# Second layer norm folded into the keys of the cross-attention, and an epsilon added by a second small sum

## The chip, the core and the metric

The kernel runs on one core of a Trainium2 chip. Time is device microseconds (us) of one execution. A core has five engines with a queue each: PE (TensorE, matmuls), DVE (VectorE), ACT (ScalarE), POOL (GpSimd) and SP (SyncE, here DMA issue alone). An engine works through its queue in order; engines wait for each other on semaphores.

## The reference

A decoder layer on `x` of shape (2, 2048, 512): linear attention with rotary embedding, a cross-attention in which 77 context rows score local windows of the layer-normed stream, and an int8-quantised product. Cut to its frame:

```python
def _layernorm(x, axis=-1, eps=1e-05):
    m = jnp.mean(x, axis=axis, keepdims=True)
    v = jnp.var(x, axis=axis, keepdims=True)
    return (x - m) / jnp.sqrt(v + eps)

# linear attention, 16 heads of 32
num = jnp.einsum('bhed,bhld->bhle', vk, q)
attn = num[..., :-1] / (num[..., -1:] + 1e-6)
...
# cross-attention: c_t is the layer-normed stream, q the context
hid = jnp.tanh(jnp.einsum('btc,pc->btp', c_t, W_p))
p_t = Sq * jax.nn.sigmoid(jnp.einsum('btp,op->bto', hid, V_p))
scores = jnp.einsum('btwq,cq,btc->btw', qw, W_a, c_t)
a_t = jax.nn.softmax(scores, axis=-1) * gauss
...
x = x + _L0_attn_ref(_layernorm(x, axis=-1), Wq, Wk, Wv, Wo)
x = x + _L0_xattn_ref(ctx, _layernorm(x, axis=-1), W_a, W_p, V_p)
x = x + _L0_ffn_ref(_layernorm(x, axis=-1), rhs)
```

## The kernel before, in words

The 4096 rows of the stream are 32 tiles of 128 rows (NT = 32, 16 a batch). Every engine has its own hand-written queue: a function `a_step` for stage A and `b_step` for stage B, called for i = -2, -1, 0, ...; the code's order is the engine's order. There is no scheduler. Within a step i the engines work on tiles of different age: the tile in work is i less a lag that the condition `has(i, lag)` names.

Stage A (the first half of the time) normalises a tile, forms keys and queries by split-precision products (`product`, line 881), rotates them (DVE multiplies, lines 620 and 621; POOL adds and subtracts, lines 331 and 333) and sums up key-value products. DVE's lines 695 and 700 make the low part of the keys and add up the keys; line 706 writes the queries. While stage A runs, the keys of the cross-attention are formed once: `gw` holds for each batch and each 128-row chunk the 100 columns of W_p (the tanh part) beside 82 columns of W_a times the context.

Stage B is a software pipeline of 32 tiles. In step i:

- POOL: `prod` of tile i+1 (line 359), the second norm's scale of tile i-3 (lines 322 and 324), the third norm's scale of tile i-7 (the same two lines), then three passes over 512 columns: `y9` (375), `qn` (377), `yo` (385).
- DVE: a reciprocal of the attention's denominators (760), the third norm's mean and variance (612), the second norm's bias (608), the low part of the queries (596), the denominators' sum (776), `att` (783), x1 (788), the third norm's bias (608), the tanh part's sum (800), the second norm's statistics (602), x2 (807), a maximum (812), the window's first comparison (822), small ones (826, 612), the epsilon on the denominators (832), a reciprocal (837), the window's second comparison (840), the scores (849), the third norm's statistics (602) and the scores' maximum (855).
- ACT: the exponentials (517, 531), the second norm itself (399 into `cn`), tanh (541), the third norm (399 into `wv_s`), quantisation (582, 524) and copies out of PSUM.
- PE: P1, four transposes of `qn` (1029); P2, the output product (881); P4, the keys' product `gw` (1055); P7, P6, P5 (1065, 1074, 1082); P3, transposes of `cn` (1090); P8, the int8 product (1100).

Line numbers are those of the kernel before, with which the profile's lines begin.

Of the kernel before, what the change touches and what calls it, by code (L numbers as in the profile page):

```python
# [21 lines left out]
P = 128  # L22
# [8 lines left out]
HEADS = 16  # L31
# [6 lines left out]
def decoder_kernel(nc, x, ctx_nat, ctx_T, wq, wk, wv, wo, wa_T, wp_T, v_p, rhs_T, rope, positions,  # L38
# [18 lines left out]
    with ExitStack() as ctx:  # L57
# [6 lines left out]
        def sem(name):  # L64
# [35 lines left out]

        st = sb("st", [P, 3, 2, 6], F32)
        sm_ = sb("sm_", [P, 2, 16], F32)
# [12 lines left out]
        kr, qr, acc = F[:, 6], F[:, 7], F[:, 8]  # L115
        prod, qn, cn, cT, small = F[:, 0], F[:, 1:3], F[:, 3:5], F[:, 5:7], F[:, 7:9]

# [36 lines left out]
            ksum_mm ksb_set y_out_a y_out_d kvt_mm kvt_set M_mm mh_set ml_set  # L154
            G_mm g_out wp_out
# [3 lines left out]
            bn2_done stats2 eps2 rstd2 norm2_set normed2  # L159
            P3_done cT_set P4_done hid_set z_set tz_set p_set n1_set n_set s_set mx_set  # L160
            e_set sq_set g_set rs_set a_set P5_done aT_set P6_done x2_set
# [146 lines left out]
        def _(pool):  # L308
# [3 lines left out]
            pool.memset(consts[:, 2:3], 0.0).then_inc(s["const_set"], 1)  # L312
            pool.wait_ge(s["const_set"], 4)

            def norm_scale(n, t, slot, reader, read):

                v = st[:, n - 1, slot]
# [18 lines left out]
            def a_step(bb, i, slot):  # L336
                if has(i, -2):
                    norm_scale(1, i + 2, slot, "normed1", i + 1)
                if has(i, 0):

                    pool.wait_ge(s["xh_set"], i + 1)
                    if some(i - 1):
                        pool.wait_ge(s["Y_done"], i - 1)
                    pool.tensor_tensor(xl[:, slot, :], xn[:, slot, :], f32(xh[:, slot, :]), ALU.subtract)\
                        .then_inc(s["xl_set"], 1)
                    rope_add(i, kT1, kT2, kr, "kmul", "kadd1", "kadd", "ksum_set", i)
                    rope_add(i, qT1, qT2, qr, "qmul", "qadd1", "qadd", "q_set", i)

            def b_step(bb, i, slot):
# [11 lines left out]
                if has(i, 3):  # L361
                    norm_scale(2, i - 3, 1 - slot, "normed2", i - 4)
                if has(i, 0):
# [4 lines left out]
                if has(i, 7):  # L368
                    norm_scale(3, i - 7, 1 - slot, "normed3", i - 8)
                if has(i, 9):  # L370
# [21 lines left out]
        def _(act):  # L392
# [3 lines left out]
            def norm(n, t, slot, dst, src):  # L396
                v = st[:, n - 1, slot]
# [111 lines left out]
            def b_step(bb, i, slot):  # L509
# [61 lines left out]
                if has(i, 7):  # L571
                    act.wait_ge(s["P8_done"], i - 6)
                    if some(i - 7):
                        act.wait_ge(s["y9_set"], i - 7)
                    act.activation(y8, psF[:, :], ACT.Copy, scale=st[:, 2, 1 - slot, 2:3])\  # L575
                        .then_inc(s["y8_set"], 1)
                if has(i, 6):

                    act.wait_ge(s["inv_set"], i - 5)
                    if some(i - 6):  # L580
                        act.wait_ge(s["nq_set"], i - 6)
                    act.activation(u3, c3, ACT.Copy, scale=st[:, 2, slot, 1:2], bias=ROUND)\
                        .then_inc(s["u_set"], 1)
# [10 lines left out]
        def _(dve):  # L594
# [9 lines left out]
            def norm_bias(n, t, slot):  # L604

                v = st[:, n - 1, slot]
                dve.wait_ge(s[f"rstd{n}"], t + 1)
# [3 lines left out]
            def aggregate(n, t, slot):  # L611
                dve.bn_aggr(st[:, n - 1, slot, 0:2], [bn1, bn2, bn3][n - 1][:, :])\  # L612
                    .then_inc(s[f"stats{n}"], 1)
# [38 lines left out]
            def a_step(bb, i, slot):  # L652
# [63 lines left out]
            def y_out(n):  # L716
# [31 lines left out]
            def b_step(bb, i, slot):  # L748
                den_h = den[:, 0, 0:HEADS].rearrange("p (c n) -> p c n", c=DC)
                if has(i, 7):  # L750
# [22 lines left out]
                if has(i, -1):  # L773

                    dve.wait_ge(s["prod_set"], i + 2)
                    dve.tensor_reduce(den_h, prod.rearrange("p (c h n i) -> p c n h i", c=DC, h=2, n=HG),
                                      AX_XY, ALU.add).then_inc(s["den_g"], 1)
# [31 lines left out]
                if has(i, 7):  # L809

                    dve.wait_ge(s["normed3"], i - 6)
                    dve.tensor_reduce(st[:, 2, 1 - slot, 0:1], c3, AX_X, ALU.max, apply_absolute_value=True)\
                        .then_inc(s["amax_set"], 1)
                if has(i, 2):

                    dve.wait_ge(s["bn2_done"], i - 1)
                    if some(i - 3):
                        dve.wait_ge(s["normed2"], i - 3)
                if has(i, 4):
# [4 lines left out]
                if has(i, 7):  # L824
                    dve.wait_ge(s["amax_set"], i - 6)
                    dve.tensor_scalar(st[:, 2, 1 - slot, 2:3], st[:, 2, 1 - slot, 0:1], 1e-12, 1.0 / INT8_MAX, ALU.max, ALU.mult)\
                        .then_inc(s["sc_set"], 1)
                if has(i, 2):
                    aggregate(2, i - 2, slot)
                if has(i, -1):  # L830
                    dve.wait_ge(s["den_g"], i + 2)
                    dve.tensor_scalar(den[:, 2, :].rearrange("p (c h n) -> p c h n", c=DC, h=2),  # L832
                                      den_h.unsqueeze(2).broadcast_to([P, DC, 2, HG]), 1e-6, None, ALU.add)\
                        .then_inc(s["den_e"], 1)
                if has(i, 7):
# [36 lines left out]
        def _(pe):  # L872
# [18 lines left out]
            def a_step(bb, i, slot):  # L891
# [65 lines left out]
            def context_keys(q):  # L957
# [61 lines left out]
            def b_step(bb, i, slot):  # L1019
# [138 lines left out]
```

## Time and profile before

| | |
|---|---|
| median of 3 runs | 581.3 us (581.24 to 581.4) |
| the profiled execution | 581.13 us, of it 579.3 us span from first to last instruction |
| busy over the span | PE 547.2 us (94%), DVE 460.2 (79%), POOL 381.9 (66%), ACT 284.3 (49%) |
| stage A | 0 to about 309 us, PE back to back |
| stage B | about 309 to 528 us for its 32 steps, then a tail to 579 us in which the pipeline drains |

A timeline line gives start (us from the span's start), duration (us), engine, source line, operation, output tile <- input tiles, shapes and a count where equal neighbours are merged; the bracket at the end is idle time in front of it and what ended that. Instructions on an engine overlap a little in the records: the next one starts about 0.08 us ahead of the end of the last, so the distance of two starts is what an instruction costs its engine.

### The profile page before, as it was taken

Reading aid. Unit: us, or ns where it says so; the run is one execution under the profiler, and the core shown is the slowest. Engines: PE = TensorE matmul, PEld = TensorE weight load, DVE = VectorE, ACT = ScalarE, POOL = GpSimd, SP = SyncE. Lnnn points to the kernel's source line nnn. Section 1 sums busy time; section 2 is a strip of 40 time slices with the busy share of each in tenths; the row PEclk is TensorE's granted clock in tenths of the full one; section 3 lists DMA queues with packets and bytes.
Section 4 is the critical chain, followed back from the end, with each engine's and each line's share of the span. In section 5 each row is a group of like instructions: output and inputs, shape, how many; then the busy total and the mean of one; then the engine's idle time right before and its main releaser. Section 6 shows DMA issues by size and latency. Waiting matters only on the chain.

```text
span 579.3 us, 9252 instructions
## 1 busy us (share of the span) xinstructions
PE 547.2 (94%) x2653; PEld 419.6 (72%) x2668; DVE 460.2 (79%) x1152; ACT 284.3 (49%) x646; POOL 381.9 (66%) x488
## 2 busy tenths in 40 slices
PE   4899999999999999999998999999999999999853
PEld 3688888888878888888876787776766676667511
DVE  5877777776877677777766799999999999999760
ACT  5222222221263122222222468888777778879963
POOL 1666666665565476666655566888888888887655
PEclk9999999999999999999999999999999999999965
DMA  6610110115010101101100111222222121222111
GB/s 225 215 38 19 37 38 19 37 46 194 19 38 19 36 19 37 37 18 38 26 12 0 44 49 37 74 74 74 74 74 74 58 69 59 74 72 93 38 55 54
DMA packets 19597, 33.50 MB, mean 58 GB/s; under 512 B 3513, under 2 KB 3897, under 8 KB 19547
## 3 DMA queue, kind: packets, MB, share of 16 engines
q1 hardware_dynamic: 19547, 32.91, 18.0%
q8 instruction: 22, 0.36, 0.2%
q14 instruction: 28, 0.23, 0.1%
HBM read 24.51 MB, written 8.39 MB: 57 GB/s over the span
## 4 chain that ended last, share of the span: by engine, by line
PE 67%; DVE 17%; issue 7%; POOL 6%; ACT 2%; POOLq 0%; DVEq 0%; DMA 0%; SPq 0%; ACTq 0%
PE bank L881 50%; PE bank L1055 3%; PE bank L920 2%; DVE den L832 2%; DVE bn L602 2%; PE bank L1074 2%; PE bank L1100 2%; DVE q_x L807 2%; POOL st L324 2%; DVE q_x L788 2%; PE bank L1029 1%; PE bank L1005 1%; PE bank L1090 1%; POOL wv_s L375 1%; DVE F L822 1%
## 5 line engine op out<-in xcount | busy, mean ns | idle before, releaser
L881 PE MATMUL bank<-wkh,R 128*128 128x512 f32 x384 | 132.0, 405 | 1.5 <-DVE R L596 1.4
L881 PE MATMUL bank<-wqh,R 128*128 128x512 f32 x384 | 132.9, 407 | 0.0
L322 POOL TENSOR_TENSOR st<-st,consts 128x1 f32<-128x1 f32 x96 | 19.5, 203 | 118.7 <-DVE st L612 118.7
L881 PE MATMUL bank<-R 128*128 128x512 f32 x384 | 94.0, 393 | 0.0
L331 POOL TENSOR_TENSOR F<-F 128x256 f32<-128x256 f32 x64 | 58.9, 920 | 51.0 <-DVE F L621 50.9
L881 PEld LDWEIGHTS bank<-wkh,R 128*128 128x128 f32 x384 | 73.3, 191 | 19.1 <-DVE R L596 1.8
L620 DVE TENSOR_TENSOR F<-bank,rope_s 128x512 f32<-128x512 f32 x64 | 44.1, 689 | 50.7 <-PE bank L881 50.7
L881 PEld LDWEIGHTS bank<-R 128*128 128x128 f32 x384 | 72.0, 188 | 16.8 <-issue 1.0
L881 PEld LDWEIGHTS bank<-wqh,R 128*128 128x128 f32 x384 | 72.5, 189 | 15.4
L881 PE MATMUL bank<-wkl,R 128*128 128x512 f32 x192 | 76.9, 400 | 0.0
L881 PE MATMUL bank<-wql,R 128*128 128x512 f32 x192 | 75.7, 394 | 0.0
L394 ACT ACTIVATE R<-bank 128x512 fp32r<-128x512 f32 x64 | 37.9, 592 | 66.7 <-PE bank L920 60.7
L399 ACT ACTIVATE F<-xin,st 128x512 f32<-128x512 f32 x32 | 26.2, 819 | 86.8 <-DVE st L608 86.8
L333 POOL TENSOR_TENSOR F<-F 128x256 f32<-128x256 f32 x64 | 61.3, 958 | 0.0
L324 POOL TENSOR_TENSOR st<-st,consts 128x1 f32<-128x1 f32 x96 | 53.2, 554 | 7.5
L423 ACT ACTIVATE R<-F 128x512 fp32r<-128x512 f32 x32 | 20.3, 635 | 72.4 <-POOL F L333 72.4
L596 DVE TENSOR_TENSOR R<-bank,R 128x512 fp32r<-128x512 f32 x64 | 43.7, 683 | 5.8 <-ACT R L394 5.6
L1055 PE MATMUL bank<-gw,F 128*128 128x182 f32 x256 | 45.9, 321 | 2.3 <-DVE F L849 2.3
L1055 PEld LDWEIGHTS bank<-gw,F 128*128 128x128 f32 x256 | 40.1, 189 | 8.4 <-issue 7.4
L602 DVE BATCH_NORM_STATS2 bn<-q_x 128x6 f32<-128x512 f32 x64 | 44.1, 689 | 0.1
L621 DVE TENSOR_TENSOR F<-bank,rope_s 128x512 f32<-128x512 f32 x64 | 43.6, 681 | 0.0
L375 POOL TENSOR_TENSOR wv_s<-wv_s,rsb 128x512 f32<-128x512 f32 x32 | 40.7, 1272 | 4.2 <-ACT wv_s L575 4.2
(103 smaller groups left out, 1105.1 us busy)
## 6 DMA issues: line engine op xcount, KB each, us to landing
xin<-in_x SPq DMA_DIRECT2D x64, 256.0 KB, 2.7
out<-yo SPq DMA_DIRECT2D x32, 256.0 KB, 2.0
q_x<-in_wk SPq DMA_DIRECT2D x4, 256.0 KB, 3.9
q_x<-in_wq SPq DMA_DIRECT2D x4, 256.0 KB, 5.9
q_x<-in_rhs_T SPq DMA_DIRECT2D x1, 1024.0 KB, 5.8
q_x<-in_wa_T SPq DMA_DIRECT2D x1, 1024.0 KB, 8.1
wv_s<-in_wv SPq DMA_DIRECT2D x1, 1024.0 KB, 5.6
wo_s<-in_wo SPq DMA_DIRECT2D x1, 1024.0 KB, 7.6
```

Of the source, the lines that this page charges most:

```text
L324: pool.tensor_tensor(v[:, 3:4], v[:, 2:3], consts[:, 1:2], ALU.pow).then_inc(s[f"rstd{n}"], 1)
L331: pool.tensor_tensor(halves(r)[:, :, 0, :], halves(t1)[:, :, 0, :], halves(t2)[:, :, 1, :], ALU.subtract).then_inc(s[add1], 1)
L333: pool.tensor_tensor(halves(r)[:, :, 1, :], halves(t2)[:, :, 0, :], halves(t1)[:, :, 1, :], ALU.add).then_inc(s[add], 1)
L375: pool.tensor_tensor(y9, y8, rsb[:, :], ALU.mult).then_inc(s["y9_set"], 1)
L394: act.activation(dst, src, ACT.Copy).then_inc(s[name], 1)
L399: act.activation(dst, src, ACT.Identity, bias=v[:, 5:6], scale=v[:, 3:4])\
L596: dve.tensor_tensor(dst, src, f32(hi), ALU.subtract).then_inc(s[name], 1)
L602: dve.bn_stats([bn1, bn2, bn3][n - 1][:, :], src).then_inc(s[f"bn{n}_done"], 1)
L620: dve.tensor_tensor(heads(t1), heads(ps[:, :]), over_heads(at(rope_s[:, 0], t - batch(bb, t) * T)), ALU.mult)
L621: dve.tensor_tensor(heads(t2), heads(ps[:, :]), over_heads(at(rope_s[:, 1], t - batch(bb, t) * T)), ALU.mult)\
L881: last = pe.matmul(ps, a(c), m(c), start=opens and c == 0 and k == 0, stop=closes and c == n - 1 and k == 2)
L1055: last = pe.matmul(psS[:, 0:GW], cT[:, 1 - slot, c * P:(c + 1) * P], gw[:, batch(bb, i - 3), c, :], start=c == 0, stop=c == DC - 1)
```

## The change

The second norm's result `cn` is no longer formed. A normed tile is (x - mean) times a scale for each row. The mean is taken out of the keys instead: from every column of `gw` its mean over the 512 rows is subtracted once, at the end of stage A, so that a product of the raw x1 with it gives what centred rows would give. The scale, one number for each row of a tile, then goes into the activations that read the product: it is the `scale` operand of tanh and of the softmax's exp. The exp's bias, the negative maximum, has to be scaled too, which a new DVE instruction on one column does (`nb_set`). In each step of stage B this takes away the bias on DVE and the normalising activation on ACT, and P3 transposes x1 itself. The statistics get four slots in place of two, since the scale is read later.

Apart from that, the 1e-6 on the denominators is no longer added by a `tensor_scalar` with a broadcast input: a buffer holds each of the 16 sums beside a constant 1e-6, and a `tensor_reduce` over such pairs writes the 32 denominators.

```diff
+            pool.memset(den[:, 0, 0:2 * HEADS].rearrange("p (g e) -> p g e", e=2)[:, :, 1], 1e-6)\
+                .then_inc(s["const_set"], 1)
...
-                    norm_scale(2, i - 3, 1 - slot, "normed2", i - 4)
+                    norm_scale(2, i - 3, 1 - slot, "e_set", i - 6)
...
-                    act.wait_ge(s["mx_set"], i - 3)
+                    act.wait_ge(s["nb_set"], i - 3)
...
-                                   bias=sm_[:, slot, 4:5], accum_out=sm_[:, slot, 5:6]).then_inc(s["e_set"], 1)
-                if has(i, 2):
-                    if some(i - 3):
-                        act.wait_ge(s["P3_done"], i - 3)
-                    norm(2, i - 2, slot, cn[:, slot, :], at(q_x, i - 2))
+                                   bias=sm_[:, slot, 7:8], scale=st[:, 1, (i - 4) % 4, 3:4],
+                                   accum_out=sm_[:, slot, 5:6]).then_inc(s["e_set"], 1)
...
-                    act.activation(hid, psS[:, 0:PH], ACT.Tanh).then_inc(s["hid_set"], 1)
+                    act.wait_ge(s["rstd2"], i - 2)
+                    act.activation(hid, psS[:, 0:PH], ACT.Tanh, scale=st[:, 1, (i - 3) % 4, 3:4]).then_inc(s["hid_set"], 1)
...
+                if now == NT - 2:
+                    center_keys()
...
+            def center_keys():
+
+                dve.wait_ge(s["gc_mm"], B)
+                for n in range(B):
+                    dve.scalar_tensor_tensor(gw[:, n], psX[:, n * GW:(n + 1) * GW].unsqueeze(1).broadcast_to([P, DC, GW]),
+                                             -1.0 / D, gw[:, n], ALU.mult, ALU.add).then_inc(s["gc_set"], 1)
...
-                if has(i, 3):
-                    norm_bias(2, i - 3, 1 - slot)
...
-                    dve.tensor_scalar(den[:, 2, :].rearrange("p (c h n) -> p c h n", c=DC, h=2),
-                                      den_h.unsqueeze(2).broadcast_to([P, DC, 2, HG]), 1e-6, None, ALU.add)\
+                    dve.tensor_reduce(den[:, 2, :].rearrange("p (c h n) -> p c h n", c=DC, h=2),
+                                      den_e.unsqueeze(2).broadcast_to([P, DC, 2, HG, 2]), AX_X, ALU.add)\
                         .then_inc(s["den_e"], 1)
...
+                    dve.wait_ge(s["mx_set"], i - 3)
+                    dve.wait_ge(s["rstd2"], i - 3)
+                    dve.tensor_scalar(sm_[:, slot, 7:8], sm_[:, slot, 4:5], st[:, 1, (i - 4) % 4, 3:4], None, ALU.mult)\
+                        .then_inc(s["nb_set"], 1)
...
+                if now == NT - 2:
+                    key_sums()
...
-                    pe.wait_ge(s["kvt_set"], 1)
+                    pe.wait_ge(s["gc_set"], B)
...
+            def key_sums():
+
+                pe.wait_ge(s["kvt_set"], 1)
+                pe.wait_ge(s["wp_out"], B)
+                for n in range(B):
+                    for c in range(DC):
+                        last = pe.matmul(psX[:, n * GW:(n + 1) * GW], ones[:, :], gw[:, n, c, :],
+                                         start=c == 0, stop=c == DC - 1)
+                    last.then_inc(s["gc_mm"], 1)
...
-                    pe.wait_ge(s["normed2"], i - 1)
+                    pe.wait_ge(s["x1_set"], i - 1)
...
-                        last = pe.transpose(psCT[:, c * P:(c + 1) * P], cn[:, slot, c * P:(c + 1) * P],
+                        last = pe.transpose(psCT[:, c * P:(c + 1) * P], q_x[:, i - 2, c * P:(c + 1) * P],
```

Three places show how the queues stand before and after. The first is DVE in a step of stage B, from the window's first comparison to the start of the next step; brackets name the semaphores that an instruction waits for. Before:

```order
L822 TENSOR_SCALAR F<-pos_s,sm_ 128x81 [waits p_set,normed2,bn2_done]
L826 TENSOR_SCALAR st<-st 128x1 [waits amax_set]
L612 BN_AGGR st<-bn 128x2
L832 TENSOR_SCALAR den<-den 128x32 [waits den_g]
L837 RECIPROCAL st<-st 128x1 [waits sc_set]
L840 SCALAR_TENSOR_TENSOR F<-pos_s,sm_,F 128x81 [waits n1_set]
L849 SCALAR_TENSOR_TENSOR F<-F,bank 128x81 [waits n_set,stats3,x2_set]
L602 BN_STATS bn<-q_x 128x6
L855 TENSOR_REDUCE sm_<-F 128x1 [waits s_set]
L760 RECIPROCAL den<-den 128x32 [waits den_e,qn_set,y8_set,bn3_done]
L612 BN_AGGR st<-bn 128x2
L608 TENSOR_SCALAR st<-st 128x1 [waits rstd2]
```

DVE at the same place after the change, where the old lines 822, 832, 840, 849, 855 and 760 have the numbers 829, 839, 847, 856, 862 and 769:

```order
L829 TENSOR_SCALAR F<-pos_s,sm_ 128x81 [waits p_set,e_set,bn2_done]
L833 TENSOR_SCALAR st<-st 128x1 [waits amax_set]
L612 BN_AGGR st<-bn 128x2
L839 TENSOR_REDUCE den<-den 128x32 [waits den_g]
L844 RECIPROCAL st<-st 128x1 [waits sc_set]
L847 SCALAR_TENSOR_TENSOR F<-pos_s,sm_,F 128x81 [waits n1_set]
L856 SCALAR_TENSOR_TENSOR F<-F,bank 128x81 [waits n_set,stats3,x2_set]
L602 BN_STATS bn<-q_x 128x6
L862 TENSOR_REDUCE sm_<-F 128x1 [waits s_set]
L866 TENSOR_SCALAR sm_<-sm_,st 128x1 [waits rstd2,mx_set]
L769 RECIPROCAL den<-den 128x32 [waits den_e,qn_set,y8_set,bn3_done]
L612 BN_AGGR st<-bn 128x2
```

The epsilon is a reduction now, line 866 is new between the maximum and the next step's reciprocal, and the bias (608, waiting for rstd2) behind the aggregate is gone.

The second place is PE at the end of stage A, after the query product of tile 30. After the change, with the key sums (eight matmuls) ahead of the key-value sum:

```order
L892 MATMUL bank<-wqh,R 128x512
L989 MATMUL bank<-gw,ones 128x182 [waits wp_out,kvt_set]
L989 MATMUL bank<-gw,ones 128x182 x7
L892 MATMUL bank<-R 128x512 [waits xl_set,kl_set]
L892 MATMUL bank<-R 128x512 x11
```

Before, the key-value sum followed the product at once; nothing else in this part of the queue has moved.

The third place is DVE at the end of stage A, between the queries of tile 30 and the start of tile 31, as a piece of the difference:

```order
 L700 SCALAR_TENSOR_TENSOR F<-F 128x512 [waits acc_zero,ksum_set]
 L706 TENSOR_SCALAR q_x<-F 128x512 [waits qadd]
+L731 SCALAR_TENSOR_TENSOR gw<-bank,gw 128x728 [waits gc_mm]
+L731 SCALAR_TENSOR_TENSOR gw<-bank,gw 128x728
 L664 CAST R<-F 128x512 [waits Y_done,normed1]
 L620 TENSOR_TENSOR F<-bank,rope_s 128x512 [waits kadd,K_done]
```

The two centring instructions stand ahead of tile 31's cast and rotation.

## Rows read from the trace of the kernel before

**Rows 1.** Busy time of each engine in three steps of stage B.

```profile
core 0: us, PE busy (x) PEld busy (x) DVE busy (x) ACT busy (x) POOL busy (x), PEclk, DMA share, GB/s
...
384.00:407.00 23.00, 22.84 (x119) 15.74 (x118) 22.47 (x71) 18.61 (x49) 18.98 (x25) 1.00 0.21 70
```

**Rows 2.** Timeline of PE: the transposes that open steps 10, 11 and 31.

```profile
370.00 0.60 PE L1029 MATMUL bank<-id_s,F 128*128 128x128 f32 x4
377.04 0.65 PE L1029 MATMUL bank<-id_s,F 128*128 128x128 f32 x4
...
527.56 0.60 PE L1029 MATMUL bank<-id_s,F 128*128 128x128 f32 x4
```

**Rows 3.** Timeline of POOL, stage B, one step from `prod` to the next.

```profile
400.78 1.29 POOL L359 TENSOR_TENSOR F<-q_x,ksb 128x512 f32<-128x512 f32 x1
...
404.04 0.19 POOL L322 TENSOR_TENSOR st<-st,consts 128x1 f32<-128x1 f32 x1 [1.19 <-DVE st L612]
...
404.82 1.28 POOL L375 TENSOR_TENSOR wv_s<-wv_s,rsb 128x512 f32<-128x512 f32 x1
...
408.31 1.30 POOL L359 TENSOR_TENSOR F<-q_x,ksb 128x512 f32<-128x512 f32 x1
```

**Rows 4.** Timeline of DVE in the same step.

```profile
400.62 0.26 DVE L822 TENSOR_SCALAR F<-pos_s,sm_ 128x81 f32<-128x81 f32 x1
...
400.95 1.17 DVE L832 TENSOR_SCALAR den<-den 128x32 f32<-128x32 f32 x1
...
402.11 0.28 DVE L840 SCALAR_TENSOR_TENSOR F<-pos_s,sm_,F 128x81 f32<-128x81 f32 x1
402.53 0.24 DVE L849 SCALAR_TENSOR_TENSOR F<-F,bank 128x81 f32<-128x81 f32 x1
...
403.29 0.22 DVE L855 TENSOR_REDUCE sm_<-F 128x1 f32<-128x81 f32 x1
403.42 0.34 DVE L760 RECIPROCAL den<-den 128x32 f32<-128x32 f32 x1
403.68 0.12 DVE L612 BATCH_NORM_AGGREGATE st<-bn 128x2 f32<-128x6 f32 x1
403.72 0.18 DVE L608 TENSOR_SCALAR st<-st 128x1 f32<-128x1 f32 x1
403.82 0.68 DVE L596 TENSOR_TENSOR R<-bank,R 128x512 fp32r<-128x512 f32 x1
...
404.56 0.67 DVE L776 TENSOR_REDUCE den<-F 128x16 f32<-128x512 f32 x1
```

**Rows 5.** Timeline of DVE, line 832 in steps 8 and 9.

```profile
356.80 0.15 DVE L832 TENSOR_SCALAR den<-den 128x32 f32<-128x32 f32 x1
...
363.33 1.13 DVE L832 TENSOR_SCALAR den<-den 128x32 f32<-128x32 f32 x1
```

**Rows 6.** Timelines of DVE and POOL in a step of stage A.

```profile
223.53 0.68 DVE L695 SCALAR_TENSOR_TENSOR R<-F,R 128x512 fp32r<-128x512 f32 x1
224.13 1.23 DVE L700 SCALAR_TENSOR_TENSOR F<-F 128x512 f32<-128x512 f32 x1
...
223.69 1.12 POOL L331 TENSOR_TENSOR F<-F 128x256 f32<-128x256 f32 x1 [1.26 <-DVE F L621]
224.78 1.18 POOL L333 TENSOR_TENSOR F<-F 128x256 f32<-128x256 f32 x1
```

**Rows 7.** Timelines of DVE and POOL in stage B's last step.

```profile
527.55 0.70 DVE L822 TENSOR_SCALAR F<-pos_s,sm_ 128x81 f32<-128x81 f32 x1
...
526.90 1.29 POOL L385 TENSOR_TENSOR yo<-q_x,wv_s 128x512 f32<-128x512 f32 x1
```

**Rows 8.** Chain of waits: one P4. Timeline of DVE: end of stage A.

```profile
330.61 1.24 PE bank L1055 x8
...
298.17 0.69 DVE L620 TENSOR_TENSOR F<-bank,rope_s 128x512 f32<-128x512 f32 x1 [1.12 <-PE bank L881]
```

**Rows 9.** Timeline of DVE: an instruction that waits for the one ahead of it.

```profile
147.41 2.28 DVE L638 TENSOR_REDUCE sm_<-q_x 128x4 f32<-128x2048 f32 x1
149.72 0.17 DVE L641 TENSOR_SCALAR sm_<-sm_ 128x4 f32<-128x4 f32 x1
```

More of the change, by code:

```diff
@@ L99, in decoder_kernel @@
         bn3 = sb("bn3", [P, 6], F32)
-        st = sb("st", [P, 3, 2, 6], F32)
+        st = sb("st", [P, 3, 4, 6], F32)
         sm_ = sb("sm_", [P, 2, 16], F32)
@@ L115, in decoder_kernel @@
         kr, qr, acc = F[:, 6], F[:, 7], F[:, 8]
-        prod, qn, cn, cT, small = F[:, 0], F[:, 1:3], F[:, 3:5], F[:, 5:7], F[:, 7:9]
+        prod, qn, cT, small = F[:, 0], F[:, 1:3], F[:, 5:7], F[:, 7:9]
         c3, u3, y8, y9 = (wv_s[:, n, :] for n in range(4))
@@ L154, in decoder_kernel @@
             ksum_mm ksb_set y_out_a y_out_d kvt_mm kvt_set M_mm mh_set ml_set
-            G_mm g_out wp_out
+            G_mm g_out wp_out gc_mm gc_set
             r_amax r_sc r_scl r_inv r_u r_q rT_mm rq_set rdiag rsb_mm rsb_set
@@ L158, in decoder_kernel @@
             P1_done qTh_set qTl_set P2_done x1_set
-            bn2_done stats2 eps2 rstd2 norm2_set normed2
-            P3_done cT_set P4_done hid_set z_set tz_set p_set n1_set n_set s_set mx_set
+            bn2_done stats2 eps2 rstd2
+            P3_done cT_set P4_done hid_set z_set tz_set p_set n1_set n_set s_set mx_set nb_set
             e_set sq_set g_set rs_set a_set P5_done aT_set P6_done x2_set
@@ L312, in _ @@
             pool.memset(consts[:, 2:3], 0.0).then_inc(s["const_set"], 1)
-            pool.wait_ge(s["const_set"], 4)
+            pool.memset(den[:, 0, 0:2 * HEADS].rearrange("p (g e) -> p g e", e=2)[:, :, 1], 1e-6)\
+                .then_inc(s["const_set"], 1)
+            pool.wait_ge(s["const_set"], 5)
             def norm_scale(n, t, slot, reader, read):
-                v = st[:, n - 1, slot]
+                v = st[:, n - 1, t % 4]
                 pool.wait_ge(s[f"stats{n}"], t + 1)
@@ L337, in a_step @@
                 if has(i, -2):
-                    norm_scale(1, i + 2, slot, "normed1", i + 1)
+                    norm_scale(1, i + 2, slot, "normed1", i - 1)
                 if has(i, 0):
@@ L368, in b_step @@
                 if has(i, 7):
-                    norm_scale(3, i - 7, 1 - slot, "normed3", i - 8)
+                    norm_scale(3, i - 7, 1 - slot, "normed3", i - 10)
                 if has(i, 9):
@@ L396, in norm @@
             def norm(n, t, slot, dst, src):
-                v = st[:, n - 1, slot]
+                v = st[:, n - 1, t % 4]
                 act.wait_ge(s[f"norm{n}_set"], t + 1)
@@ L574, in b_step @@
                         act.wait_ge(s["y9_set"], i - 7)
-                    act.activation(y8, psF[:, :], ACT.Copy, scale=st[:, 2, 1 - slot, 2:3])\
+                    act.activation(y8, psF[:, :], ACT.Copy, scale=st[:, 2, (i - 7) % 4, 2:3])\
                         .then_inc(s["y8_set"], 1)
@@ L581, in b_step @@
                         act.wait_ge(s["nq_set"], i - 6)
-                    act.activation(u3, c3, ACT.Copy, scale=st[:, 2, slot, 1:2], bias=ROUND)\
+                    act.activation(u3, c3, ACT.Copy, scale=st[:, 2, (i - 6) % 4, 1:2], bias=ROUND)\
                         .then_inc(s["u_set"], 1)
@@ L604, in norm_bias @@
             def norm_bias(n, t, slot):
-                v = st[:, n - 1, slot]
+                v = st[:, n - 1, t % 4]
                 dve.wait_ge(s[f"rstd{n}"], t + 1)
@@ L611, in aggregate @@
             def aggregate(n, t, slot):
-                dve.bn_aggr(st[:, n - 1, slot, 0:2], [bn1, bn2, bn3][n - 1][:, :])\
+                dve.bn_aggr(st[:, n - 1, t % 4, 0:2], [bn1, bn2, bn3][n - 1][:, :])\
                     .then_inc(s[f"stats{n}"], 1)
@@ L748, in b_step @@
             def b_step(bb, i, slot):
-                den_h = den[:, 0, 0:HEADS].rearrange("p (c n) -> p c n", c=DC)
+                den_e = den[:, 0, 0:2 * HEADS].rearrange("p (c n e) -> p c n e", c=DC, e=2)
                 if has(i, 7):
@@ L775, in b_step @@
                     dve.wait_ge(s["prod_set"], i + 2)
-                    dve.tensor_reduce(den_h, prod.rearrange("p (c h n i) -> p c n h i", c=DC, h=2, n=HG),
+                    dve.tensor_reduce(den_e[:, :, :, 0], prod.rearrange("p (c h n i) -> p c n h i", c=DC, h=2, n=HG),
                                       AX_XY, ALU.add).then_inc(s["den_g"], 1)
@@ L811, in b_step @@
                     dve.wait_ge(s["normed3"], i - 6)
-                    dve.tensor_reduce(st[:, 2, 1 - slot, 0:1], c3, AX_X, ALU.max, apply_absolute_value=True)\
+                    dve.tensor_reduce(st[:, 2, (i - 7) % 4, 0:1], c3, AX_X, ALU.max, apply_absolute_value=True)\
                         .then_inc(s["amax_set"], 1)
@@ L816, in b_step @@
                     dve.wait_ge(s["bn2_done"], i - 1)
-                    if some(i - 3):
-                        dve.wait_ge(s["normed2"], i - 3)
+                    if some(i - 5):
+                        dve.wait_ge(s["e_set"], i - 5)
                 if has(i, 4):
@@ L825, in b_step @@
                     dve.wait_ge(s["amax_set"], i - 6)
-                    dve.tensor_scalar(st[:, 2, 1 - slot, 2:3], st[:, 2, 1 - slot, 0:1], 1e-12, 1.0 / INT8_MAX, ALU.max, ALU.mult)\
+                    dve.tensor_scalar(st[:, 2, (i - 7) % 4, 2:3], st[:, 2, (i - 7) % 4, 0:1], 1e-12, 1.0 / INT8_MAX, ALU.max, ALU.mult)\
                         .then_inc(s["sc_set"], 1)
@@ L836, in b_step @@
                     dve.wait_ge(s["sc_set"], i - 6)
-                    dve.reciprocal(st[:, 2, 1 - slot, 1:2], st[:, 2, 1 - slot, 2:3]).then_inc(s["inv_set"], 1)
+                    dve.reciprocal(st[:, 2, (i - 7) % 4, 1:2], st[:, 2, (i - 7) % 4, 2:3]).then_inc(s["inv_set"], 1)
                 if has(i, 4):
@@ L968, in context_keys @@
                 last.then_inc(s["G_mm"], 1)
+            def key_sums():
[6 more added lines that the diff above has]
+                    last.then_inc(s["gc_mm"], 1)
             def rhs_scales():
                 pe.wait_ge(s["rdiag"], DC)
-                pe.wait_ge(s["const_set"], 4)
+                pe.wait_ge(s["const_set"], 5)
                 pe.wait_ge(s["ksb_set"], 1)
```

## The prediction

> **What bounds the kernel now.** I read the shares of busy time by stage first, then PE's timeline for the length of a step, then DVE's and POOL's timelines of one step side by side. The shares settle nothing: over three steps of stage B, PE is busy 22.84 of 23.00 us and DVE 22.47 [rows 1]. PE's records hide short waits, so its step lengths tell more. Step 10 begins at 370.00 and step 11 at 377.04, 7.04 us apart, with PE back to back. From step 11 to step 31 it is (527.56 - 377.04) / 20 = 7.526 us [rows 2]. So PE needs 7.04 us a step and something else makes it 7.53 for 20 steps.
>
> That is DVE and POOL together. Line 832 adds 1e-6 to 32 numbers; it takes 0.15 us in step 8 and 1.13 in step 9, the first in which POOL has all of its passes [rows 5]. In the step shown it runs from 400.95 to 402.12, and POOL's line 359 runs from 400.78 to 402.07 [rows 3, 4]. It ends as POOL's pass ends: DVE waits for POOL, though no semaphore says so. Line 832 is long in 21 steps (9 to 29). Line 822 does the same where it meets a pass: 0.70 us in place of 0.26, ending at 528.25 with line 385 ending at 528.19 [rows 4, 7].
>
> From this a loop closes. Call E the end of line 359 (402.07). DVE is let go, works through 840, 849, the statistics, 855 and 760, and starts the third norm's aggregate (612) at 403.68, E + 1.61. POOL gets it at 404.04 (+0.36), and from there works without a gap through the third norm's scale, 375, 377, 385 and the next 359, which ends at 409.61 (+5.57) [rows 3, 4]. 1.61 + 0.36 + 5.57 = 7.54, the step. **Every step of stage B from 9 to 29 costs what this loop costs**; the time of the other instructions of DVE, ACT's norm among them, costs nothing as long as it lies off it.
>
> **The change part by part.**
>
> *The epsilon.* A reduction replaces line 832. Line 776, a reduction of 512 elements, takes 0.67 us beside POOL's line 375 [rows 3, 4], its plain length, so I take it that the new one is not held either. The question is what is late next. Behind it stand 837 and 840. Line 840 has two tensor inputs in SBUF. No row shows it beside a long POOL pass, since 832 has always waited that pass out ahead of it. Stage A shows two instructions of this kind: 695 starts at 223.53 and ends at 224.21; POOL's 331 starts at 223.69 and ends only at 224.81; 700 is issued at 224.13 and ends at 225.36, 0.55 after 331; POOL's 333 ends at 225.96, 0.60 after 700 [rows 6]. Line 700 does the work of 695 (0.68) in 1.23. They take turns, whole instruction by whole instruction. So I expect **line 840 to inherit the wait of 832**: 822 is let go when 385 ends, line 359 follows at once, and 840, some 0.4 us later, finds it in flight until E.
>
> The Trainium skill has two rules here. One speaks against the edit (VectorE: DVE Perf Modes, "Rules for kernel authors": a reduction runs at the lowest rate, so expect it to be slow on a hot path); by it alone the epsilon would become dearer, but the 0.15 and 1.13 us of line 832 say that the wait is the price here and not the rate. The other (SBUF — State Buffer, "Who interferes with whom") has a VectorE instruction with two SBUF inputs block against a GpSimd one that reads SBUF, and a reduction never; by it line 840 waits as I take it to, and the sum is the one below. Rows 6 show that on lines 695 and 700; no row shows it on 840.
>
> What is gained is small, then. Before, 840 ended at E + 0.32 (402.39). After, it ends a little behind E: 700 needed 0.55 behind the release for 512 columns, about one column a nanosecond, so 81 need some 0.1 (an estimate from these rows). Gain 0.22 us on the loop (0.04 if it takes its whole 0.28 from E; I take 0.22, as 700, too, had less than its whole length left). The reduction itself costs DVE perhaps 0.05 more than 832's bare 0.15; it lies in front of 840, in the time that 840 waits, so on the loop it costs nothing. If 840 did not wait, it would cost these 0.05.
>
> *The scaled bias of exp (line 866).* It stands between 855 and 760, on the loop, and waits for 855 to end. Now 760 starts 0.13 after 855 starts (403.29, 403.42), since nothing there waits [rows 4]. After: 855 runs its 0.22; a waiting instruction starts 0.03 behind (line 641 behind 638 [rows 9]) or 0.14 behind (849 behind 840: 402.39 to 402.53 [rows 4]); a one-column instruction takes 0.10 before the next starts (608 to 596 [rows 4]). That is 0.35 to 0.46 in place of 0.13: +0.22 to +0.33. 760 waits for four semaphores, which can no longer be looked at ahead, so I take the upper middle, **+0.29**; ends 0.10 (no wait shows) and 0.50 (both waits at 0.14, and again as much ahead of 760).
>
> *The second norm's bias and activation.* 608 stands behind 612, off the loop: nothing. ACT's norm is off it too. Tanh's new wait for rstd2 is for a number that POOL made a step earlier. P3 now waits for x1 alone, which is ready earlier.
>
> So a step of the loop goes from 7.54 to 7.54 - 0.22 + 0.29 = 7.61; 21 steps x 0.07 = **+1.5 us** (ends 0 and 3.2).
>
> *Steps 5 to 8, not held.* DVE alone makes these: from 832 in step 8 to 832 in step 9, 6.53 us [rows 5]. They get 0.29 for line 866 and 0.05 for the reduction and lose 0.10 for the bias: 4 x 0.24 = **+1.0 us** (0 to 1.8).
>
> *Key sums.* Eight matmuls of 182 columns; four of these make a P4 and take 1.24 us [rows 8], so 2.48. They stand in front of tile 31's key product, and DVE's 620 waits for that product (1.12 us idle [rows 8]), then POOL and the start of stage B wait for DVE. Nothing covers them: **+2.5 us**. The two centrings on DVE (728 columns each, some 0.8 us by the rate of 695) lie in DVE's wait for that product, which grows from 1.1 to 3.6 us: nothing. Without that cover they would cost 1.7 us.
>
> *The tail* has a few steps with line 866 and without ACT's norm: 0, within 0.6 either way (two times 0.29, an estimate).
>
> **Sum**, against the profiled execution's own 581.13 us (0.17 below the median of 581.3): 581.13 + 2.48 + 1.0 + 1.5 = **586.1 us**. With all low ends 581.13 + 2.48 - 0.6 = 583.0; with all high ones 581.13 + 2.48 + 1.8 + 3.2 + 0.6 = 589.2.
>
> **The rivals.**
>
> *Line 840 is not held (faster).* Then DVE's step is its free 6.53 + 0.24 = 6.77 and, with some waiting of 822 for 385, still under PE's 7.04: PE sets the pace. 20 x (7.526 - 7.04) = 9.7, and 581.13 + 2.48 - 9.7 = **573.9 us**. For it: 840 is 0.28 in every record. Against it: it never stood beside a long pass, and rows 6. It decides from the first step in which 840 runs its 0.28 while 359 is in flight. Chance 0.13, times 572.5 to 576.
>
> *Line 866 costs one issue alone (no change).* At +0.10 the loop is 7.54 - 0.12 = 7.42: 21 x 0.12 = 2.5 us back, as much as the key sums cost: 581.13 + 2.48 - 2.5 + 0.2 = **581.3 us**. For it: short DVE instructions otherwise cost 0.06 to 0.10. Against it: 866 reads what 855 has just made. Chance 0.08.
>
> *The waits pile up, or the new reduction is held as 832 was (slower still).* At +0.50 for line 866 the loop is 7.82: 21 x 0.28 = 5.9, and 4 x 0.45 = 1.8 in the free steps: 581.13 + 2.48 + 7.7 = **591.3 us**. If the reduction is held, 840 comes behind E as now, nothing is gained, and at 0.29 it is 581.13 + 2.48 + 1.0 + 6.1 = 590.7 us. Against it: rows 4 on reductions. Chance 0.07.
>
> **How the numbers follow.** The forecast, 840 inherits the wait, has 0.72, with 583.0 to 589.2 as its own range. What can be told from no change is about 0.2% (1.2 us), so same is 580.1 to 582.5. Faster is the first rival and a little more: 0.14. Same is the second: 0.08. Slower is the rest: 0.78. The range takes in the forecast and the two near rivals, 580.8 to 591.0, and leaves out the fast rival and the ends of the others.
>
> **What would show it.** Right: line 847 (the old 840) at 0.9 to 1.1 us in 21 steps, ending with POOL's 359, the new reduction near 0.2 everywhere, steps of PE at about 7.6, the start of stage B 2.5 us later. Wrong: 847 at 0.28 and steps at 7.04 to 7.1 (first rival); steps under 7.5 with 847 long (second); 839 over 1 us (third). The key sums are wrong if tile 31's key product does not start 2.5 us later.

## The result, and the profile after

The changed kernel takes **586.07 us** (median of 4 runs, 585.95 to 587.67) against 581.35 for the kernel before, a ratio of 1.0091 (95% interval 1.0075 to 1.0107): slower by 0.9%, or 4.7 us. The profiled execution took 585.95 us, of it 584.1 us span, 4.8 more than before. Three pieces make these up; each is read below.

Executions of one kernel differ: the four of the changed kernel by 1.7 us, and two traces of one other kernel (the one without key sums, below) by 1.44 us as early as tile 31's first transposes. So the start of stage B is read as the distance from tile 31's first transposes to the first P1. PE's timeline, before:

```profile
289.18 0.60 PE L920 MATMUL bank<-id_s,F 128*128 128x128 f32 x4
...
309.75 0.60 PE L1029 MATMUL bank<-id_s,F 128*128 128x128 f32 x4
```

And after, with the key sums (989) and later P1s (old line 1029, now 1052), which answer to [rows 2]:

```profile
289.06 0.60 PE L931 MATMUL bank<-id_s,F 128*128 128x128 f32 x4
...
292.29 2.64 PE L989 MATMUL bank<-gw,ones 128*128 128x182 f32 x16
...
312.07 0.60 PE L1052 MATMUL bank<-id_s,F 128*128 128x128 f32 x4
...
402.95 0.66 PE L1052 MATMUL bank<-id_s,F 128*128 128x128 f32 x4 [0.23 <-POOL F L379]
...
410.58 0.66 PE L1052 MATMUL bank<-id_s,F 128*128 128x128 f32 x4 [0.24 <-POOL F L379]
...
532.14 0.60 PE L1052 MATMUL bank<-id_s,F 128*128 128x128 f32 x4
```

The distance was 20.57 us and is 23.01: **+2.44** for the key sums (and 0.12 off the difference, since these transposes happened to come that much sooner). From the first P1 to the last, P1 of step 31, it was 217.81 and is 220.07: **+2.26** in stage B's steps. A held step is 7.63 us (402.95 to 410.58) in place of 7.52 to 7.55. PE now shows the wait in its own records, 0.24 us on POOL's `qn` (379). The tail, from the last P1 to the end, is 0.2 us longer, which is less than tails of one kernel differ by (52.15 and 50.82 us in the two traces without key sums). 2.44 - 0.12 + 2.26 + 0.2 = 4.8.

One step of the kernel before is no measure for the others: between the starts of steps 21 and 22 PE has 7.82 us. POOL's timeline shows why; POOL takes the aggregate up 0.65 us after its start (456.43) in place of 0.36:

```profile
457.08 0.19 POOL L322 TENSOR_TENSOR st<-st,consts 128x1 f32<-128x1 f32 x1 [1.47 <-DVE st L612]
```

The changed kernel has no such step, so the 2.26 us understate what its held steps cost by 0.29. What made POOL late is not shown.

One held step, POOL's timeline, which answers to [rows 3] (old 359 is 361):

```profile
404.10 1.29 POOL L361 TENSOR_TENSOR F<-q_x,ksb 128x512 f32<-128x512 f32 x1
...
411.72 1.30 POOL L361 TENSOR_TENSOR F<-q_x,ksb 128x512 f32<-128x512 f32 x1
```

DVE's timeline of the same step, which answers to [rows 4]:

```profile
404.27 0.18 DVE L839 TENSOR_REDUCE den<-den 128x32 f32<-128x64 f32 x1
...
404.45 1.04 DVE L847 SCALAR_TENSOR_TENSOR F<-pos_s,sm_,F 128x81 f32<-128x81 f32 x1
405.63 0.24 DVE L856 SCALAR_TENSOR_TENSOR F<-F,bank 128x81 f32<-128x81 f32 x1
...
406.39 0.22 DVE L862 TENSOR_REDUCE sm_<-F 128x1 f32<-128x81 f32 x1
406.64 0.21 DVE L866 TENSOR_SCALAR sm_<-sm_,st 128x1 f32<-128x1 f32 x1
406.82 0.35 DVE L769 RECIPROCAL den<-den 128x32 f32<-128x32 f32 x1
407.09 0.12 DVE L612 BATCH_NORM_AGGREGATE st<-bn 128x2 f32<-128x6 f32 x1
```

The reduction (839) runs 0.18 us beside POOL's 361 and the second comparison (847, old 840) runs 1.04: it starts 0.35 after 361 and ends at 405.49, 0.10 after 361 does (E = 405.39). Over the whole run, minimum, median and maximum in ns of the two lines:

```profile
L839 DVE TENSOR_REDUCE den<-den x32: 178/182/220, 309.5 to 526.4; 128x32 f32<-128x64 f32 x32
...
L847 DVE SCALAR_TENSOR_TENSOR F<-pos_s,sm_,F x32: 280/1043/1055, 335.9 to 557.1; 128x81 f32<-128x81 f32 x32
```

So the wait went from the epsilon to the comparison behind it. From E to line 856 it is 0.24 us, where it was 0.46 to the old 849: 0.22 won. From 862 to 769 it is 0.43, where it was 0.13 from 855 to 760: 0.30 lost to line 866. The aggregate (612) starts at E + 1.70 instead of E + 1.61, and the step is longer by that 0.09.

At the end of stage A, DVE's timeline shows the two centrings and the start of tile 31's keys, which answers to [rows 8]:

```profile
296.49 1.73 DVE L731 SCALAR_TENSOR_TENSOR gw<-bank,gw 128x728 f32<-128x728 f32 x2
...
300.51 0.69 DVE L620 TENSOR_TENSOR F<-bank,rope_s 128x512 f32<-128x512 f32 x1 [1.96 <-PE bank L892]
```

Behind the centrings DVE still waits 1.96 us for PE.

### The profile page after: what moved, and what is told of

Its sections match the earlier page's. It is cut to its first block, busy times and chain, and to the rows that moved or that the text cites. A ratio compares the mean times of both kernels' runs of the same rounds, so it can differ in the third digit from the quotient of the medians.

```text
span 584.1 us, 9269 instructions
## 1 busy us (share of the span) xinstructions
PE 548.0 (94%) x2684; PEld 421.2 (72%) x2684; DVE 463.8 (79%) x1154; ACT 270.6 (46%) x614; POOL 381.8 (65%) x489
## 4 chain that ended last, share of the span: by engine, by line
PE 57%; DVE 24%; issue 9%; POOL 6%; ACT 1%; DVEq 1%; POOLq 1%; DMA 0%; SPq 0%; ACTq 0%
PE bank L892 46%; DVE F L847 4%; DVE bn L602 3%; DVE q_x L814 3%; POOL st L326 2%; DVE q_x L795 2%; PE bank L931 2%; DVE F L829 2%; PE bank L1078 2%; PE bank L1028 1%; DVE att L790 1%; DVE F L856 1%; PE bank L1097 1%; DVE st L612 1%; DVE sm_ L862 1%
## 5 line engine op out<-in xcount | busy, mean ns | idle before, releaser
L1078 PEld LDWEIGHTS bank<-gw,F 128*128 128x128 f32 x256 | 41.6, 189 | 6.1 <-issue 3.5
L346 POOL TENSOR_TENSOR R<-F,R 128x512 fp32r<-128x512 f32 x32 | 41.5, 1297 | 3.4 <-DVE R L664 3.4
```

Of the source, the lines that this page charges most:

```text
L1078: last = pe.matmul(psS[:, 0:GW], cT[:, 1 - slot, c * P:(c + 1) * P], gw[:, batch(bb, i - 3), c, :], start=c == 0, stop=c == DC - 1)
```

## The experiments

**Each half alone.** The first kernel is the one before with the epsilon edit and nothing else:

```diff
-    dve.tensor_scalar(den[:, 2, :]..., den_h..., 1e-6, None, ALU.add)
+    dve.tensor_reduce(den[:, 2, :]..., den_e..., AX_X, ALU.add)
```

> The kernel before with the epsilon edit alone: the pair-wise reduction in the place of the tensor_scalar at L832, nothing folded, no key sums. The theory (VectorE's two-SBUF-input subtraction at L840 inherits the wait on GpSimd's port, and the step is let go 0.22 us earlier): held steps of 7.32 in place of 7.54 us, some 21 of them, so about 576.7 us against 581.35, with an L840 of some 1.0 us and an L832 of 0.18. Rival A (the wait merely moves, with no gain): 581.3. Rival B (the subtraction is not held): TensorE's pace of 7.04 us, about 571 to 572.

Measured: 576.27 us, ratio 0.9917 (0.9898 to 0.9936). PE's P1 in two steps, and the second comparison (842 here):

```profile
405.72 0.66 PE L1031 MATMUL bank<-id_s,F 128*128 128x128 f32 x4
...
413.04 0.66 PE L1031 MATMUL bank<-id_s,F 128*128 128x128 f32 x4
```

```profile
L842 DVE SCALAR_TENSOR_TENSOR F<-pos_s,sm_,F x32: 280/1041/1053, 333.3 to 547.1; 128x81 f32<-128x81 f32 x32
```

The step is 7.32 us, 0.22 less than before, with the comparison held. The epsilon edit is a gain of 5 us by itself, and it is as small as it is because the wait is inherited (without either wait it is over 9, as shown below). The second kernel undoes that edit in the changed kernel, which leaves the folding:

```diff
-    dve.tensor_reduce(den[:, 2, :]..., den_e..., AX_X, ALU.add)
+    dve.tensor_scalar(den[:, 2, :]..., den_h..., 1e-6, None, ALU.add)
```

> The changed kernel with the epsilon as an added scalar again (only the folding, with key sums, centring and the bias product L866, is left of the change). The theory: the tensor_scalar is held again, the held step is 7.63 + 0.22 = 7.85 us, and the time is about 586.1 + 21 to 23 x 0.22 = 590.7 to 591.1 us. Rival (the epsilon edit is worth nothing): 586.1, with the whole loss due to the folding. Rival (the folding is nearly free and the reduction is what costs): below 585.

Measured: 589.87 us, ratio 1.016 (1.0134 to 1.0185), steps of 7.84 us. Rows of DVE:

```profile
405.58 1.15 DVE L837 TENSOR_SCALAR den<-den 128x32 f32<-128x32 f32 x1
...
406.72 0.28 DVE L845 SCALAR_TENSOR_TENSOR F<-pos_s,sm_,F 128x81 f32<-128x81 f32 x1
```

The epsilon is held again and the comparison behind it is not. 7.54, 7.32, 7.84 and 7.63: the two halves add up, -0.22 and +0.30 a step. **The change is a gain of about 5 us and a loss of about 9 in one.** (-5.1 and +8.5 by the medians leave 3.4 where 4.7 was measured; the 1.3 between lies within the intervals of the three ratios, each about 1 us or more to either side.)

**Why the comparison waits.** The changed kernel, with the mask that lines 829 and 847 pass on put into PSUM, so that 847 has one SBUF tensor input in place of two (and 829 writes to PSUM, which ends its own wait for POOL's pass as well: 0.46 us before the edit, 0.30 after):

```diff
-    msk = small[:, :, 104:104 + CW]
+    msk = psAT[:, 2 * P:2 * P + CW]
```

> The changed kernel with the mask of L829 put into PSUM, so that the subtraction at L847 has one SBUF input only; nothing else changes. The theory (L847 waits because both of its inputs are in SBUF while GpSimd's elementwise work runs): L847 falls from 1.04 to 0.2 to 0.3 us, VectorE no longer waits for GpSimd's product, the step falls to TensorE's own 7.04 us, and the time to about 574 us (586.1 less 21 x 0.59). Rival (L847 is long for another reason, its place behind the reduction or its own cost): no change, 586 us. Rival (the wait is inherited by the next VectorE instruction with two SBUF inputs in the row): about 585 to 586 with a new long line.

Measured: 572.28 us, ratio to the kernel before 0.9857 (0.9831 to 0.9883). The comparison, and busy time in three steps (the columns of [rows 1]):

```profile
L847 DVE SCALAR_TENSOR_TENSOR F<-pos_s,sm_,bank x32: 279/281/292, 336.1 to 544.0; 128x81 f32<-128x81 f32 x32
```

```profile
384.00:407.00 23.00, 23.00 (x131) 17.63 (x129) 21.88 (x76) 18.22 (x52) 20.51 (x27) 1.00 0.23 70
```

```profile
407.48 1.29 POOL L361 TENSOR_TENSOR F<-q_x,ksb 128x512 f32<-128x512 f32 x1
...
407.99 0.28 DVE L847 SCALAR_TENSOR_TENSOR F<-pos_s,sm_,bank 128x81 f32<-128x81 f32 x1
```

Line 847 is 0.28 in every step, also where it runs within POOL's pass as in these two rows. PE is busy for the whole of the stretch, and its steps are 7.01 to 7.02 us. No other line takes the wait over in a way that PE would feel. This settles the cause: both tensor inputs in SBUF beside POOL's elementwise pass. The Trainium skill (SBUF — State Buffer, "Who interferes with whom") has the wait for two SBUF inputs and none for a reduction; lines 847 (1.04 and 0.28 us) and 839 (0.18) agree.

The same edit on the kernel before, with and without the epsilon's:

> The kernel before with the epsilon edit and the mask in PSUM, and no folding. The theory (with neither the epsilon nor the subtraction held, VectorE waits for no GpSimd instruction in the step): TensorE's pace of 7.04 us, 581.35 - 21 x 0.50 = about 571 us. Rival (another VectorE line takes the wait over): 577 to 581 us.

> The kernel before with the mask in PSUM alone, the epsilon added by tensor_scalar as before. The theory (the tensor_scalar at L832 is held whatever the mask does, and the subtraction behind it starts after the product's end): between 579 us (if the subtraction is a little shorter with one SBUF input) and 581.4 us, steps of 7.4 to 7.54 us. Rival (the subtraction alone is what is held): about 571 us.

Measured: with both edits 571.74 us, ratio 0.9843 (0.9825 to 0.986), steps of 7.03 to 7.04; with the mask alone 578.55 us, ratio 0.9953 (0.9939 to 0.9968), steps of 7.51 to 7.54 but for one of 7.82 and three of 7.04 to 7.21 behind it, the epsilon held (1.114 us in the median). The time is 0.5 us below the expected end: in the trace the epsilon escapes the wait in one of these steps (0.16 us) and part of it in the next (0.77). The traced execution was the slowest of seven (581.75), so what the others did is not seen. So both holds have to go, and with both gone the kernel is 1.5% faster than before, **with or without the folding** (571.74 and 572.28, their intervals overlap). At PE's pace the work that the folding takes off ACT and DVE buys nothing that shows, and of the 2.4 us of its key sums the two traces give back 0.5 in the steps (207.44 against 207.90 from first P1 to last) and 1.1 in the tail; the latter is within what tails of one kernel differ by.

**What line 866 costs.** In the changed kernel, made in the next step, behind the third norm's aggregate:

```diff
@@ has(i, 7): aggregate(3, ...)
+    if has(i, 5):
+        dve.wait_ge(s["mx_set"], i - 4)
+        dve.wait_ge(s["rstd2"], i - 4)
+        dve.tensor_scalar(sm_[:, 1 - slot, 7:8], ...).then_inc(s["nb_set"], 1)
@@ behind line 862
-    dve.tensor_scalar(sm_[:, slot, 7:8], ...).then_inc(s["nb_set"], 1)
```

> The changed kernel with the bias product of L866 put off the stretch between the subtraction and TensorE's release: it runs behind the third norm's aggregation of the following step. The theory (L866 stands on the loop and costs 0.30 us of each held step): steps of 7.33 us, about 586.1 - 21 x 0.30 = 579.8 us. Rival (it hides behind its neighbours and costs an issue of some 0.04 us): about 585.3 us. Rival (in its new place it delays the release of the following step or the exp on ScalarE that reads it): 586 us or more.

Measured: 584.88 us, ratio 1.0068 (1.0048 to 1.0088): 1.2 us gained where 6.3 were expected. The steps fall into two kinds, 7.37 and 7.81 us. One of each in DVE's timeline, the first comparison (834) and the second (852), and POOL's `prod` in the same two steps:

```profile
405.35 1.40 DVE L834 TENSOR_SCALAR F<-pos_s,sm_ 128x81 f32<-128x81 f32 x1
...
413.15 0.26 DVE L834 TENSOR_SCALAR F<-pos_s,sm_ 128x81 f32<-128x81 f32 x1
...
413.65 1.01 DVE L852 SCALAR_TENSOR_TENSOR F<-pos_s,sm_,F 128x81 f32<-128x81 f32 x1
```

```profile
405.41 1.28 POOL L361 TENSOR_TENSOR F<-q_x,ksb 128x512 f32<-128x512 f32 x1
...
413.21 1.35 POOL L361 TENSOR_TENSOR F<-q_x,ksb 128x512 f32<-128x512 f32 x1
```

The first comparison now starts 0.06 us ahead of `prod` in both steps, so their starts do not tell who goes first. Where the first comparison does (0.26), the second waits as before. Where it does not (1.40, ending 0.06 behind `prod`), it takes the whole wait itself, and five more instructions stand behind E than in the other case. So the same product was made by ScalarE instead, which leaves DVE's row as it is but for line 866:

```diff
-    dve.tensor_scalar(sm_[:, slot, 7:8], sm_[:, slot, 4:5], st[...], None, ALU.mult)
+    act.activation(sm_[:, slot, 7:8], sm_[:, slot, 4:5], ACT.Copy, scale=st[...])
```

> The changed kernel with the bias product of L866 made by ScalarE, just ahead of the exp that reads it, so that VectorE has one instruction less between the subtraction and TensorE's release and the same order else. The theory (L866 on VectorE costs 0.30 us of each held step, and in the run with the product moved behind the aggregation the gain was lost in steps where the mask was held in place of the subtraction, because VectorE ran 0.3 us later against GpSimd): all held steps at 7.33 us, none at 7.8, so 21 x 0.30 = 6.3 us less than the changed kernel, about 579.8 us. Rival (the steps of 7.8 us come with any faster loop): steps of both lengths again, 582 to 585 us. Rival (the exp, which waits for two ScalarE instructions in a row, is late for the step): 585 us or more.

Measured: 584.65 us, ratio 1.0061 (1.0041 to 1.0081). Both lengths again, but in two stretches of one execution: eight steps of PE at 7.73 to 7.80, one of 7.93, then eleven at 7.32 to 7.34. Rows of either stretch, the comparisons (833, 851), the exp's sum (783) and POOL's `prod`:

```profile
397.40 1.07 DVE L833 TENSOR_SCALAR F<-pos_s,sm_ 128x81 f32<-128x81 f32 x1
...
398.72 0.28 DVE L851 SCALAR_TENSOR_TENSOR F<-pos_s,sm_,F 128x81 f32<-128x81 f32 x1
...
401.51 0.16 DVE L783 RECIPROCAL sm_<-sm_ 128x1 f32<-128x1 f32 x1 [0.52 <-ACT bank L537]
...
488.08 0.25 DVE L833 TENSOR_SCALAR F<-pos_s,sm_ 128x81 f32<-128x81 f32 x1
...
488.57 1.04 DVE L851 SCALAR_TENSOR_TENSOR F<-pos_s,sm_,F 128x81 f32<-128x81 f32 x1
```

```profile
397.12 1.29 POOL L361 TENSOR_TENSOR F<-q_x,ksb 128x512 f32<-128x512 f32 x1
...
488.21 1.29 POOL L361 TENSOR_TENSOR F<-q_x,ksb 128x512 f32<-128x512 f32 x1
```

In the second stretch the mask (the first comparison's output) starts 0.04 us behind `prod` and is not held. The loop is the one that the theory had, and it is 7.33: line 866 costs 0.30 us a step. In the first the mask comes 0.28 us behind `prod` and takes the wait; that delays ScalarE, whose exp then lets DVE go 0.52 us late, and the next mask comes behind `prod` again. The expectation of 7.33 in all steps fell; the price of the instruction stood. That the late exp keeps the first stretch going is read from these rows and was not tried apart.

With line 866 made twice, the second time into a column that nobody reads:

> The changed kernel with the bias product of L866 made twice, the second into an unread column. The theory (an instruction of VectorE between the subtraction and TensorE's release lengthens each held step by what it takes from the next one, here 0.1 to 0.2 us since the second does not depend on the first): steps of 7.73 to 7.83 us, 588.2 to 590.3 us. Rival (a small instruction hides behind its neighbours): steps of 7.63 to 7.67 us, 586 to 587 us.

Measured: 588.8 us, ratio 1.0132 (1.0109 to 1.0155), steps of 7.69. That is 0.06 more for the second product, between the two expectations (7.63 to 7.67, 7.73 to 7.83) and in neither. DVE's rows:

```profile
408.94 0.21 DVE L866 TENSOR_SCALAR sm_<-sm_,st 128x1 f32<-128x1 f32 x1
409.07 0.20 DVE L868 TENSOR_SCALAR sm_<-sm_,st 128x1 f32<-128x1 f32 x1
409.19 0.34 DVE L769 RECIPROCAL den<-den 128x32 f32<-128x32 f32 x1
```

A one-column product that waits for nothing costs 0.06; the first, which waits for the maximum, 0.30.

**The key sums and the centring.** One kernel is without both (the scores are then those of uncentred keys), as the difference shows. A second keeps the sums on PE and leaves out the centring on DVE, that is all but the middle piece:

```diff
-    if now == NT - 2:
-        center_keys()
...
-    if now == NT - 2:
-        key_sums()
...
-    pe.wait_ge(s["gc_set"], B)
+    pe.wait_ge(s["kvt_set"], 1)
```

> The changed kernel without the key sums and without the centring of the keys, so that the scores are those of uncentred keys (this part of the computation is left out). The theory (32 matmuls on TensorE between the stages that nothing covers, 2.4 us): 586.1 - 2.4 = 583.7 us, the steps of the loop as in the changed kernel, 7.63 us. Rival (they hide in a wait that is there anyway): 586.1 us.

> The changed kernel with the key sums on TensorE, but without the centring of the keys on VectorE (the scores are those of uncentred keys; this part of the computation is left out). The theory (the centring lies in VectorE's wait for tile 31's key product and costs nothing): stage B starts as late behind tile 31's first transposes as in the changed kernel, 23.0 us; without the stalls that the run without key sums showed, 586.1 us. If these stalls (0.31 us at VectorE's reciprocal L767 in every fourth step) come with VectorE's program, which is the same as in that run, they return here and the time is 586.1 + 6 x 0.33 = 588 us; if they came by chance with that execution or with TensorE's program, they do not. Rival (the centring is on the path): 1.7 us less, 584.4 us.

Measured without both: 587.08 us, ratio 1.0105 (1.0088 to 1.0123), 1 us more than the changed kernel where 2.4 less were expected (for eight matmuls, 16 in PE's records, and not the 32 that the expectation names). Its trace shows PE's marks, and a new stall in DVE's timeline:

```profile
290.62 0.60 PE L929 MATMUL bank<-id_s,F 128*128 128x128 f32 x4
...
311.17 0.60 PE L1048 MATMUL bank<-id_s,F 128*128 128x128 f32 x4
```

```profile
398.95 0.35 DVE L767 RECIPROCAL den<-den 128x32 f32<-128x32 f32 x1 [0.31 <-issue]
```

The start of stage B does come 2.46 us sooner (20.55, against 23.01). But six times, in every fourth step, DVE's reciprocal is 0.31 us late for no releaser that the profile shows, on the loop. Five of these steps are 7.97 to 7.99 us (the first stands where PE is not yet held), and the time from the first P1 to that of step 31 is 222.03 us, 1.96 more than in the changed kernel. The rest is mostly this execution's slower stage A (1.56).

Without the centring alone: 588.98 us, ratio 1.0143 (1.0121 to 1.0165), and PE's marks

```profile
288.93 0.60 PE L929 MATMUL bank<-id_s,F 128*128 128x128 f32 x4
...
311.93 0.60 PE L1050 MATMUL bank<-id_s,F 128*128 128x128 f32 x4
```

23.00 us, as with the centring: **that is hidden, and the key sums are not.** The stalls are there again, at the same line and in the same steps. The first of the two kernels was run again:

> The kernel without key sums and centring a second time (that part of the computation is left out), for its trace: if the stall of 0.31 us in every fourth step belongs to the program, it is there again, with steps of 7.97 us; if it was that execution's own, all held steps are 7.63 us and the time is about 584 us. Stage B starts 20.6 us behind tile 31's first transposes in either case.

Measured: 587.41 us, ratio 1.01 (1.007 to 1.0129), steps of 7.98 to 8.00 in the same places. So the stall belongs to the program and not to an execution. The two kernels share DVE's program, two instructions shorter, and PE's wait for the centring that is gone; that it is DVE's program which brings the stall is likely and not shown.

## Why the prediction was right, and where it was off

The time (586.07 against 586.1) is closer than its terms were. By its steps:

- *What bounds the kernel, and the loop through DVE and POOL*: shown. Only the place of the mask changed in the kernel with the mask in PSUM, and the step fell from 7.63 to 7.02.
- *Line 840 inherits the wait of 832, gain 0.22*: shown, 0.22 in the trace and 0.22 in the kernel with the epsilon alone. The reduction's own rate, the lowest by the Trainium skill (VectorE: DVE Perf Modes, "Rules for kernel authors"), was no obstacle: 0.18 us.
- *Line 866, +0.29*: 0.30, but its two parts were both off. The product starts 0.03 behind the maximum's end, the low end of what was put in, and the reciprocal starts 0.18 behind it, where 0.10 was put in.
- *The held steps, +1.5*: too small by the step, 0.09 and not 0.07, so 21 x 0.09 = 1.9. From the first comparison of step 9 to that of step 30 the two traces differ by less, 158.47 and 160.15 us, +1.7, since the kernel before has its one step of 7.82 there. That the sum's 1.5 comes so close is luck.
- *Steps 5 to 8, +1.0*: **this is the term that failed**. From the first P1 to the first comparison of step 9 it was 53.26 us and is 53.64, +0.4 (the last 0.2 of the 2.26 come behind step 30's first comparison). A free step of DVE grew by 0.14, not 0.24: from 6.53 (822, 356.48 to 363.01) to 6.67 (829, 359.04 to 365.71), as the rows below show. What was not foreseen is that line 596 now lets its follower start 0.58 behind it, where it was 0.68. The step that failed is "DVE alone makes these": the follower, 772, takes the reciprocal of exp's sum, and before the change it started 0.03 behind the end of ACT's record for that sum (359.30), so DVE was waiting for ACT there. With the epsilon edit alone, the bias (608) still in its place, the follower starts 0.60 behind in most held steps; so some 0.08 of the 0.10 look to be this wait (it was not tried apart), and the rest comes with a shorter 596 (0.65 in place of 0.68) where the bias is gone. The misses nearly cancel, so the total says nothing about any of them. ACT's and DVE's rows, step 8 to step 9, before, and DVE's after:

```profile
359.10 0.20 ACT L531 ACTIVATION_READ_ACCUMULATOR bank<-F,sm_ 128x1 f32 x1
```

```profile
356.48 0.26 DVE L822 TENSOR_SCALAR F<-pos_s,sm_ 128x81 f32<-128x81 f32 x1
...
358.65 0.68 DVE L596 TENSOR_TENSOR R<-bank,R 128x512 fp32r<-128x512 f32 x1
359.33 0.16 DVE L772 RECIPROCAL sm_<-sm_ 128x1 f32<-128x1 f32 x1
...
363.01 0.26 DVE L822 TENSOR_SCALAR F<-pos_s,sm_ 128x81 f32<-128x81 f32 x1
```

```profile
359.04 0.26 DVE L829 TENSOR_SCALAR F<-pos_s,sm_ 128x81 f32<-128x81 f32 x1
...
361.46 0.65 DVE L596 TENSOR_TENSOR R<-bank,R 128x512 fp32r<-128x512 f32 x1
362.04 0.15 DVE L779 RECIPROCAL sm_<-sm_ 128x1 f32<-128x1 f32 x1
...
365.71 0.39 DVE L829 TENSOR_SCALAR F<-pos_s,sm_ 128x81 f32<-128x81 f32 x1
```

- *Key sums +2.48, centrings nothing*: 2.44 to 2.46, and nothing, both shown at the start of stage B by leaving them out. *Tail 0*: +0.2, no more than tails of one kernel differ by.
- *The rivals*: each named a kernel that could be built. An unheld comparison was priced at 573.9 and measured 572.28, a held epsilon beside the folding at 590.7 and measured 589.87. Line 866 at one issue would have been the price of an independent instruction (0.06), which it is not.

## What to carry to other kernels

An instruction that waits for GpSimd can hand its wait to the next one in the row that can be held, here from a `tensor_scalar` to a comparison with two inputs in SBUF; before taking one out, find all of them within the same GpSimd pass, and give each an operand in PSUM or another form. On a loop between engines count what stands between the release and the next hand-over: here an instruction that reads its neighbour's result cost 0.30 us and one that does not 0.06. And price the two halves of a change one by one, since here a gain of some 5 us was spent by a loss of some 9.

## What had not been expected

- A loop with two instructions that can be held has two speeds, 7.33 and 7.79 us, in one execution. Which of them rules is decided by less than 0.3 us between VectorE's mask and GpSimd's pass (0.04 and 0.28 behind it).
- In the two kernels with two instructions fewer in VectorE's program a stall of 0.31 us came in every fourth step, about 2 us in all, in each of three traces. The step's code is written out for each step, so no loop's jump stands there; what the stall is stays open. The Trainium skill (Runtime: NRT & Kernel Launch, "Instruction fetch mechanics") has an engine's program refilled in blocks and a crossing mostly hidden; no run here shows whether this is such a crossing.
